# A graph network kernel: one program block in place of three, biases split by VectorE, four chunks summed in the build

## What was changed

One block holds the build, the general path and the layers, so the engines no longer meet between them; waits on semaphores take the place of the meetings. `AHEAD` goes from 3 to 4: a fourth chunk is summed in the build, and the build's blocks have three banks. VectorE splits both biases behind the build, in 12 operations, and GpSimd adds nothing to x: a matmul of the parts adds the first bias before each `product`. The last tile's degrees come behind the last matmuls of the four sums. The hooks are placed anew, and the reciprocal of the degrees is taken after chunk 4 rather than chunk 1. The column of ones used for the degrees has a tensor of its own.

```diff
-        AHEAD = 3
+        AHEAD = 4
         AHEAD_AT = (1, 3, 5, 6)[0:AHEAD]
         BUILD = tuple(range(AHEAD, J))
         FIRST_BANK = (0, 1, 2, 3, 4, 1, 0)
...
                 read_flag(pool, "pool")
-                pool.wait_ge(s_xback, 16)
-                add_bias(pool, 0, K0[3]).then_inc(s_xbias, 1)
-                pool.wait_ge(s_xrest, 16)
-                add_bias(pool, K0[3], KT).then_inc(s_xbias, 1)
...
                 weights_max()
                 step_scales()
+                split = Chain(dve, s_bias)
+                split(nc.vector.memset(shares, 1.0 / 32))
+                split(nc.vector.memset(shares[0:64, :], 1.0 / 64))
+                for row, thirds in ((b0_row, b0_parts), (b_in_row, b_in_parts)):
+                    split(nc.vector.tensor_copy(thirds, row))
+                    split(nc.vector.tensor_tensor(bias_rest[0], row, thirds, ALU.subtract))
+                    split(nc.vector.tensor_copy(thirds[64:128, :], bias_rest[0][64:128, :]))
+                    split(nc.vector.tensor_tensor(bias_rest[1][96:128, :], bias_rest[0][96:128, :], thirds[96:128, :],
+                                                  ALU.subtract))
+                    split(nc.vector.tensor_copy(thirds[96:128, :], bias_rest[1][96:128, :]))
                 read_flag(dve, "dve")
...
-                for j in range(J):
-                    pe.wait_ge(s_bankfree, (KT - 1) * J + j + 1)
-                    degrees(KT - 1, j)
...
-        with nc.Block() as block:
...
-            @block.gpsimd
-            def _(pool):
-                split = Chain(pool, s_bias)
...
+                def bias(bank, thirds, c):
+                    pe.wait_ge(s_bias, BIAS_OPS)
+                    nc.tensor.matmul(by_tile(bank[:, 0:nodes(c)], c), shares, row_over(thirds, c), start=True, stop=True)
+
                 def product(c):
+                    wait(pe, u_x1, c)
+                    bias(Y, b0_parts, c)
                     pe.wait_ge(u_sum, c + 1)
-                    wait(pe, u_x1, c)
                     for i in range(SIZES[c]):
                         last = nc.tensor.matmul(Y[:, i * D:(i + 1) * D], agg[:, i * P:(i + 1) * P], w0t,
-                                                start=True, stop=True)
+                                                start=False, stop=True, skip_group_check=True)
                     last.then_inc(u_y, 1)
...
-                FIRST_HOOKS = {3: ((1, product, 0), (7, product, 1), (20, product, 2), (20, normed_to_features, 0),),
-                               4: ((0, input_product, 0), (6, normed_to_features, 1), (9, input_product, 1), (13, product, 3), (24, normed_to_features, 2),),
-                               5: ((3, input_product, 2), (14, product, 4), (14, normed_to_features, 3), (18, input_product, 3),),
-                               6: ((6, product, 5), (7, normed_to_features, 4), (11, input_product, 4), (18, normed_to_features, 5), (22, input_product, 5),),
-                               "first": ((3, product, 6), (19, normed_to_features, 6),),
+                FIRST_HOOKS = {4: ((0, product, 0), (5, product, 1), (14, product, 2), (14, normed_to_features, 0), (17, input_product, 0), (23, normed_to_features, 1),),
+                               5: ((2, product, 3), (2, input_product, 1), (12, normed_to_features, 2), (16, input_product, 2), (17, product, 4),),
+                               6: ((2, normed_to_features, 3), (6, input_product, 3), (16, product, 5), (16, normed_to_features, 4), (20, input_product, 4),),
+                               "first": ((6, product, 6), (6, normed_to_features, 5), (9, input_product, 5), (19, normed_to_features, 6),),
                                "second": ((2, input_product, 6),)}
...
                 for c in range(AHEAD):
+                    pe.wait_ge(s_bankfree, (KT - 1) * J + (cols(c).stop - 1) // WJ + 1)
                     nc.tensor.matmul(ps[FIRST_BANK[c]][:, 0:width(c)], ln_parts[:, KT - 1, 0, :],
                                      adj[:, (KT - 1) * NP + cols(c).start:(KT - 1) * NP + cols(c).stop],
                                      start=False, stop=True, skip_group_check=True).then_inc(u_agg, 1)
+                pe.wait_ge(s_bankfree, KT * J)
+                for j in range(J):
+                    last = degrees(KT - 1, j)
+                last.then_inc(s_degsum, 1)
                 for c in range(AHEAD, NCH):
                     def after(k, c=c):
                         first_layer(c, k)
...
                     dve.wait_ge(u_y, c + 1)
-                    dve.wait_ge(s_xbias, 1 if c < 3 else 2)
+                    dve.wait_ge(s_xback, 16)
+                    if c >= 3:
+                        dve.wait_ge(s_xrest, 16)
                     nc.vector.tensor_tensor(x1, Y[:, 0:nodes(c)], x1, ALU.add).then_inc(u_x1, 1)
...
                 link = Chain(dve, u_cf)
-                EARLY_SUMS = 3
+                EARLY_SUMS = 4
                 summed(0)
+                dve.wait_ge(s_degsum, 1)
                 link(nc.vector.tensor_scalar(rdeg_rows, DEG[0:J, :], 1.0, None, ALU.max))
...
-                    if c == 1:
+                    if c == 4:
                         nc.vector.reciprocal(rdeg_rows, rdeg_rows).then_inc(s_rdeg, 1)
```

More of the change, by code:

```diff
@@ L139, in graph_layers_kernel @@
         norm = sb("norm", [P, 2, 2, 4])
+        one_column = sb("one_column", [P, P + J - 1], F16)
         psum = ctx.enter_context(nc.psum_tensor("psum", [P, 8, CH], F32))
@@ L179, in graph_layers_kernel @@
         iota2 = in_agg(2 * IOTA, F16)
-        one_column, tri = in_agg(2 * P, F16), in_agg(P, F16)
-        sum_in_row = [one_column[:, P - j:2 * P - j] for j in range(J)]
+        tri = in_agg(P, F16)
+        sum_in_row = [one_column[:, J - 1 - j:J - 1 - j + P] for j in range(J)]
         eye = ident_f16[:, :]
@@ L314, in graph_layers_kernel @@
         s_soh, s_doh, s_mused, s_bankfree = sem("s_soh"), sem("s_doh"), sem("s_mused"), sem("s_bankfree")
-        s_xback, s_xrest, s_xbias, s_bias, g_xback, g_xbias = (sem("s_xback"), sem("s_xrest"), sem("s_xbias"), sem("s_bias"),
-                                                               sem("g_xback"), sem("g_xbias"))
+        s_xback, s_xrest, s_bias, s_degsum, g_xback = (
+            sem("s_xback"), sem("s_xrest"), sem("s_bias"), sem("s_degsum"), sem("g_xback"))
         x1_all = parts[:, 0:PW].bitcast(F32)
         x_split = K0[3] * D
+        in_work = carver(work[:, 4 * CH:5 * CH], CH)
+        b0_parts, b_in_parts, shares = (in_work(D, F16).bitcast(BF16) for _ in range(3))
+        bias_rest = [in_work(D) for _ in range(2)]
+        BIAS_OPS = 2 + 2 * 5
         FLAG = {}
[L322 to L325, removed]
         def read_flag(eng, name):
@@ L362, in width, with degrees @@
             return min(SIZES[c] * P, NP - K0[c] * P)
+        def degrees(k, j):
+            rows = HALF if k == KT - 1 else P
+            return nc.tensor.matmul(DEG, sum_in_row[j][0:rows, :], adj_block(k, j)[0:rows, :], start=False,
+                                    stop=True, skip_group_check=True)
         def sum_ahead(k, c):
@@ L417, in _ @@
                                    pattern=[[-1, P]], channel_multiplier=1).then_inc(s_const, 1)
-                pool.memset(one_column, 0.0).then_inc(s_id, 1)
+                pool.memset(one_column[:, :], 0.0).then_inc(s_id, 1)
                 pool.wait_ge(s_id, 4)
-                pool.memset(one_column[:, P:P + 1], 1.0).then_inc(s_zero, 1)
+                pool.memset(one_column[:, J - 1:J], 1.0).then_inc(s_zero, 1)
                 pool.memset(zeros, 0.0).then_inc(s_zero, 1)
@@ L738, in _ @@
                 nc.tensor.matmul(FLAGB, all_ones, flag_f16, start=True, stop=True).then_inc(s_flagsum, 1)
[L741 to L744, removed]
                 pe.wait_ge(p_taba, len(TAB1))
                 pe.wait_ge(p_tabb, len(TAB1))
-                nc.tensor.matmul(DEG, eye, zeros[:, 0:WJ], start=True, stop=False)
+                nc.tensor.matmul(DEG, eye, zeros[:, 0:WJ], start=True, stop=True)
                 read_flag(pe, "pe")
@@ L768, in _ @@
                                 sum_ahead(k - 1, c)
-                for j in range(J):
-                    pe.wait_ge(s_bankfree, (KT - 1) * J + j + 1)
-                    degrees(KT - 1, j)
[L774 to L798, removed]
-        with nc.Block() as block:
+            EG = 400
+            assert E <= P * EG
+            onehot_dst = rdeg[:, 0:NP].bitcast(F16)
+            iota_dst = parts[:, 0:NP]
+            src_f, dst_f = state[:, 0:EG], state[:, EG:2 * EG]
@@ new lines, in graph_layers_kernel, with edge_rows @@
+            src_g, dst_g = state[:, 2 * EG:3 * EG].bitcast(I32), state[:, 3 * EG:4 * EG].bitcast(I32)
+            onehot_src = state[:, 4 * EG:4 * EG + P].bitcast(F16)
+            iota_g = state[:, 4 * EG + P:4 * EG + P + P // 2].bitcast(F16)
+            one_column_g = state[:, 4 * EG + P + P // 2:4 * EG + 2 * P + P // 2].bitcast(F16)
+            def edge_rows(dram, tile):
```

(83 more changed lines are left out.)

## What the kernel has to compute

```python
h = jnp.maximum(_layernorm(x), 0.0)
x = x + segment_sum(h[src], dst) @ W.T + b            # first layer
g = jnp.maximum(_layernorm(x), 0.0)
h = jnp.tanh(g @ W_in + b_in)                         # first state
deg = jnp.clip(segment_sum(ones, dst), 1.0, None)[:, None]
for _ in range(12):
    agg = segment_sum(h[src], dst) / deg
    diff = jnp.tanh(gelu(agg @ W1 + b1) @ W2 + b2)
    h = h + (diff - relu(clearance) * h) * 0.5
return x + h
```

## The kernel as it stood

| what | before |
|---|---|
| median of 3 runs | 1253.33 us (1253.19 to 1253.82) |
| the profiled execution's own time | 1253.04 us |
| its span in the profile | 1251.3 us |
| TensorE busy | 1194.6 us, 95% |
| VectorE busy | 832.4 us, 67% |
| ScalarE busy | 311.1 us, 25% |
| GpSimd busy | 67.1 us, 5% |
| last degree matmuls end | 201.41 us |
| first matmul of the third block starts | 208.92 us |
| first `product` starts | 211.32 us |
| the granted clock of 200 to 220 us | 0.83 |

### Profiler output for the unedited kernel

How to read it: one execution, slowest core, us unless ns; L and a number is a source line. 1 busy time by engine, 2 the same in 40 slices (tenths; PEclk the granted TensorE clock), 3 DMA queues, 4 the chain that set the end, 5 groups by cost and what they waited for, 6 DMA issues and landing times.

```text
span 1251.3 us, 20169 instructions
## 1 busy us (share of the span) xinstructions
PE 1194.6 (95%) x8505; PEld 700.4 (56%) x8505; DVE 832.4 (67%) x1490; ACT 311.1 (25%) x616; POOL 67.1 (5%) x57
## 2 busy tenths in 40 slices
PE   3679997999999999999999999999999999999997
PEld 2556664665555555555555555555555555555555
DVE  8999998846556655566565655665557556566556
ACT  5567773322111111111111111111102111111112
POOL 9530003000000000000000000000000000000000
PEclk8669998999999999999999999999999999999999
DMA  4000001200000000000000000000000000000100
GB/s 136 2 2 1 2 2 69 82 16 1 1 1 1 1 1 1 1 1 1 1 1 1 2 1 1 1 1 1 1 1 1 2 1 1 1 1 1 54 24 29
DMA packets 10510, 13.89 MB, mean 11 GB/s; under 512 B 1226, under 2 KB 9074, under 8 KB 10036
## 3 DMA queue, kind: packets, MB, share of 16 engines
q1 hardware_dynamic: 7024, 10.94, 2.5%
q10 hardware_dynamic: 3396, 1.65, 0.4%
HBM read 7.70 MB, written 4.89 MB: 10 GB/s over the span
## 4 chain that ended last, share of the span: by engine, by line
PE 73%; DVE 8%; issue 1%; ACT 1%; DVEq 0%
PE psum L1013 57%; PE psum L1076 8%; PE psum L1086 7%; DVE work L1349 1%; DVE work L1343 1%; DVE work L1377 1%; DVE work L1330 1%; DVE agg L1324 1%; DVE work L1356 1%; DVE state L1379 1%; ACT work L1195 1%; DVE parts L1381 0%; DVE work L1328 0%; PE psum L1025 0%; PE psum L1042 0%
## 5 line engine op out<-in xcount | busy, mean ns | idle before, releaser
L1013 PE MATMUL psum<-adj,parts 128*128 128x512 f16 (+4 forms) x4361 | 843.4, 350 | 0.0
L1013 PEld LDWEIGHTS psum<-adj,parts 128*128 128x128 f16 x4361 | 422.5, 98 | 366.6 <-issue 0.8
L1195 ACT ACTIVATE work<-work 128x512 f32<-128x512 f32 (+2 forms) x85 | 49.2, 579 | 581.4 <-DVE work L1356 581.4
L1324 DVE TENSOR_TENSOR agg<-psum,rdeg 128x512 f32<-128x512 f32 (+3 forms) x85 | 52.5, 617 | 207.6 <-PE psum L1013 206.3
L1190 ACT ACTIVATE work<-psum,b_col,gelu_scale 128x512 f32<-128x512 f32 (+3 forms) x170 | 112.5, 712 | 233.7 <-PE psum L1076 233.7
L1086 PEld LDWEIGHTS psum<-w_half,work 128*128 128x128 f16 x1800 | 106.1, 98 | 23.9 <-issue 11.7
L1349 DVE SCALAR_TENSOR_TENSOR work<-work,mlp_scale 128x512 f16<-128x512 f32 (+3 forms) x170 | 115.1, 677 | 5.2
L1086 PE MATMUL psum<-w_half,work 128*128 128x128 f16 x1800 | 114.5, 219 | 3.4 <-DVE work L1349 2.7
L1076 PE MATMUL psum<-work,w_half 128*128 128x512 f16 (+3 forms) x510 | 109.2, 350 | 2.0 <-DVE work L1330 1.1
L1343 DVE TENSOR_SCALAR work<-work,mlp_scale 128x512 f16<-128x512 f32 (+3 forms) x170 | 75.6, 445 | 40.3 <-PE psum L1086 38.9
L533 ACT ACTIVATE adj<-psum 128x448 f16<-128x448 f32 x175 | 92.0, 544 | 34.3 <-PE psum L758 33.6
(11 more groups left out here) (181 smaller groups left out, 660.7 us busy)
## 6 DMA issues: line engine op xcount, KB each, us to landing
x_scratch<-parts SPq DMA_DIRECT2D x1, 1600.0 KB, 5.2
parts<-x_scratch SPq DMA_DIRECT2D x1, 1600.0 KB, 7.1
rdeg<-rdeg_scratch SPq DMA_DIRECT2D x1, 1568.0 KB, 7.7
x_scratch<-parts SPq DMA_DIRECT2D x4, 256.0 KB, 2.0
parts<-x_scratch SPq DMA_DIRECT2D x1, 896.0 KB, 6.0
parts<-in_x ACTq DMA_DIRECT2D x3, 256.0 KB
parts<-in_x ACTq DMA_DIRECT2D x4, 192.0 KB
out<-parts SPq DMA_DIRECT2D x3, 256.0 KB
```

The lines of the kernel that those rows point to most:

```text
L1013: last = nc.tensor.matmul(bank[:, 0:n_columns], parts[:, at:at + D], adj[:, k * NP + K0[c] * P:k * NP + K0[c] * P + n_columns], start=(k = ...
L1324: nc.vector.tensor_tensor(agg[:, 0:w], bank_of(NCH + n)[:, 0:w], rdeg[:, K0[c] * P:K0[c] * P + w], ALU.mult)\
```

## Expected

The prediction took VectorE and TensorE together to bound the build, with a meeting of the engines behind it. Its terms, 5 + 7.5 - 2.5 - 1.5 - 1 + 1, gave about 8.5 to 9 us less: 1244.5 us, range 1239 to 1250.

## On the chip

Run time went down by 0.54%.

The changed kernel takes 1247.01 us (median of 5 runs, 1244.15 to 1248.51) against 1253.40 us before (5 runs, 1253.19 to 1254.05): a ratio of 0.9946, 95% interval 0.9936 to 0.9957, 6.4 us less. The profiled execution took 1247.46 us, with a span of 1245.2 us.

A forecast was written before the change was run, and what follows sets the result against it.

The forecast's parts named there:

- The first product can start about 5 us earlier: Behind the build: without GpSimd's addition, stretched VectorE operations and meeting, the first product, at 211.3 us before, starts 5 us earlier.
- the twelve bias operations: On VectorE behind the build: about 0.25 us each (estimate), so that scales and biases end near 204 us.
- the flag read and branch: Between VectorE's biases (near 204 us) and the first sum, which TensorE gets near 206 rather than after 209.5.
- What the fourth chunk takes from the stretch behind the first product: Its 49 matmuls of 384 columns, 0.163 us each, leave the stretch behind the first product: about 7.5 us gained.
- the bias matmuls: On TensorE: seven added matmuls of up to 512 columns, charged 1.5 us.
- the stalls at the products: At the re-placed products: earlier VectorE work caps the gain, charged 1 us of stalls.
- The charge of 2.5 us for the longer build: In the build: the fourth chunk's matmuls return as two per tile, with three banks instead of four; 2.5 us lost.
- Gain back 1 us that TensorE's lower clock cost: After TensorE's long idle time behind the build: its lower clock had cost 1 us, which comes back.
- The way to the slower side: In the build: no TensorE slack, the fourth chunk costs 8 us, the missing bank 7 us: 1256 us; slower given 0.06.

The follow-up runs named there:

- the kernel with 5.10 us: The changed kernel with three chunks summed in the build again, four banks, three early sums and the hooks from before: 1252.97 us, ratio 0.9995.

## Afterwards

### Why the prediction was right in its range and missed its centre

**The outcome and its cause.** The kernel went from 1253.40 to 1247.01 us, against a forecast of 1244.5 us (1239 to 1250). What brought the gain is the fourth chunk summed in the build: with three chunks in the build (and the hooks that go with three) and all else as changed, the kernel took 1252.97 us, ratio 0.9995 (0.9986 to 1.0005) to the kernel before. So with the rest in place the chunk is worth 6.0 of the 6.4 us, and the rest alone (one block, biases by VectorE, later degrees) 0.4 to 0.7 us, which can't be told from nothing. It isn't that the single block does nothing: with the three blocks and their meetings put back, and the fourth chunk kept, the kernel took 1251.10 us, 4.1 us more than the changed kernel; the first product started at 215.02 us there. What the parts are worth depends on each other, so 6.0 and 4.1 don't add up to the gain. Ahead of the first product the change as a whole gained nothing; behind it, 6.4 us.

**"The first product can start about 5 us earlier": the step that failed.** It started at 211.35 us, 211.32 before. The forecast took VectorE for the engine that the first product waits for, and of VectorE it was right: the twelve bias operations took 3.27 us and ended at 203.85 us (forecast: near 204), the two operations stretched beside GpSimd's addition fell from 3.13 and 3.89 us to 0.16 and 0.17, and VectorE had the first sum ready at 207.10 us. But TensorE was later than VectorE. Its branch over the code of the general path, which isn't taken, lasted 4.67 us, 0.47 us before; 2.73 us of that were an idle gap, in which a 16 KB packet of instructions was fetched. After the gap it ran at 1.2 GHz (granted clock 0.50) through the last matmuls of the four sums, seven degree matmuls, two matmuls of the next chunk and a bias matmul up to the first product. With the general path left out the gap and the fall of the clock were gone, the first product started at 206.52 us, and the kernel took 1241.36 us; with the branch kept and only TensorE's part of the path cut short, the branch lasted 0.24 us and the kernel took 1241.61 us. That is the 5 us, and more: 4.8 us sooner than before, with the longer build already in it. The forecast had charged "the flag read and branch" to VectorE alone. Nothing in the kernel before pointed to more: the branch took 0.47 us there, and no packet of instructions fell into it. Why it was so short there, over a path of much the same length, no run shows.

**What the fourth chunk takes from the stretch behind the first product: right.** The forecast was 7.5 us. From the first product to the first matmul of the steps TensorE took 66.1 us, and with three chunks in the build and all else as changed 73.6 us: 7.5 us. For the bias matmuls (1.5 us) and the stalls at the products (1 us) the forecast had 2.5 us more in this stretch; it was 1.1 us more, 72.5 us before against the 73.6. TensorE waited 0.3 us in the stretch, before and after.

**The charge of 2.5 us for the longer build: about right.** With four chunks the build ended at 203.03 us, with three at 200.90 us: 2.1 us.

**"Gain back 1 us that TensorE's lower clock cost": wrong in sign for the stretch ahead of the first product.** Before, TensorE worked at 0.50 from 208.92 us to about 212.6; after, from 205.76 to about 212.5, some 3 us longer, with more work in it. Before, the clock had been at 0.50 in the last 2.9 us of the wait too, when there was no matmul to slow:

```profile
206.00:208.90 2.90, 0.00 (x0) 0.01 (x1) 0.69 (x3) 0.00 (x0) 0.26 (x2) 0.50 0.00 0
```

(Columns: start:end, length, busy time and count of TensorE, weight loads, VectorE, ScalarE and GpSimd, granted clock, DMA share, GB/s.) So the shorter gap didn't save the slow stretch; it moved work into it. Without the fall of the clock the way from the first matmul behind the build to the first product takes 2.94 us instead of 5.59, so it costs 2.65 us there.

**The sum.** The forecast had the first product 5 - 2.5 = 2.5 us earlier, net of the longer build. It came 0.03 us later. Behind it the forecast had 7.5 - 1.5 - 1 = 5 us of gain, or 6 with the 1 us of the clock; it was 6.4. The time lies 2.5 us above the forecast. That it lies no further off is in part luck: without the long path the kernel gained 12 us over the kernel before, more than the 8.5 to 9 of the forecast, so two errors met, a branch that was left out and a gain that was put too low.

**The way to the slower side** (a build without slack, 1256 us; its own terms give 1257) didn't come: TensorE did 296 matmuls in 30 us of the build where it had done 288, and the longer build cost 2.1 us, not 15.

**What stays open.** The five runs of the changed kernel spread over 4.4 us, those without the long path over 1.3 us (left out) and 0.9 us (cut short); the gap may vary from run to run, but only one execution of each was profiled. Why the branch took 0.47 us before and 3.37 to 5.10 us in the kernels with the change and the long path was not tried; where the code behind the branch lies, against what has been fetched by then, is a likely reason that no run here shows. One instruction packet took 1.0 us in the changed kernel, so more than the packet is in the branch.

### What to carry to other kernels

When a wait is taken away, look at what its engine does next, the branches too: they are not counted as busy time and show as a gap that nothing holds. Here the branch over a path that is never taken lasted 0.47 us before the change and 4.67 us after it, on the engine that sets the end. A cheap branch in one arrangement of the code need not be cheap in the next. Code that is rarely run should be short on that engine: cutting TensorE's part of the general path short was worth 5.4 us, though the path isn't run with these inputs (1247.01 against 1241.61 us). Moving the path to another place was not tried.

Judge the parts of a change one by one, and in the place where they are used. Undoing the fourth chunk cost 6.0 us and undoing the single block 4.1 us, of a gain of 6.4 us in all; the rest without the fourth chunk brought 0.4 to 0.7 us.

### What the hardware showed that was not expected

- A branch over long code lasted 3.37, 4.67, 4.79 and 5.10 us on TensorE's sequencer in four kernels, each time with one 16 KB packet of instructions in it; in three of them 2.73, 2.97 and 3.54 us of it showed as idle time of TensorE, as matmuls given out before covered the rest. In the kernel before, over code of much the same length (181 matmuls, against 174 in the kernel with 5.10 us), it lasted 0.47 us, and over a short body 0.24 us, both without such a packet.
- After 2.73 us without a matmul the granted clock was 0.50 for some 7 us of full work (205.76 to about 212.5 us); after a gap of 7.51 us in the kernel before it was 0.50 for some 4 us of work (208.92 to about 212.6 us). There it had been 0.50 since about 206 us, while TensorE was idle. In the two kernels without a gap it stayed at 1.00.
- A VectorE operation on 3 columns took 3.13 us, and one on 13 columns 3.89 us, while a GpSimd addition of 7.07 us ran; without it they took 0.16 and 0.17 us. Each of the two ended close to the end of one of the two instructions that make up the addition: at 202.35 and 206.27 us, against 199.18 + 3.15 = 202.33 and 202.29 + 3.95 = 206.24. The Trainium skill's "SBUF — State Buffer", section "SBUF: two separate sides", states that the two engines share a pair of SBUF ports, and that a GpSimd operation or a VectorE operation of certain kinds (a 2-port mode, or two inputs in SBUF) holds the pair for its whole instruction and blocks the other. The two traces agree with that; which kind the two VectorE operations are they don't show.
